# The last of 64 attention groups: values' product in two pairs of heads, output products in four PSUM banks

## The diff under test

Every group but the last runs as before. For the last group (63), the product with the values is computed in two passes of two heads each, 256 columns wide instead of 512, into the first halves of banks bK and bW, which no other work uses by then. The first pass waits for transposed units 0 to 2 (12 tiles, heads 0 and 1 need 10), the second for all five. Both splits are done in pairs of heads too. The four output products go to four banks: the two of the scores (`halves`), bQ and bO.

```diff
--- before.py
+++ after.py
+        LAST = GROUPS - 1
+        pair_bank = [bK[:, 0:2 * HD], bW[:, 0:2 * HD]]
+        last_bank = [halves[0], halves[1], bQ[:, :], bO[:, :]]
...
@@ TensorE @@
             turn(TURNS - 1, False, False)
-            turn(TURNS, False, False)
+
+            def last_values(i):
+
+                if i == 0:
+                    pe.wait_ge(kn_lo, GROUPS)
+                    pe.wait_ge(p_lo, UNITS * LAST + 3)
+                    pe.wait_ge(vn_split, GROUPS)
+                    pe.wait_ge(vc_split, GROUPS)
+                else:
+                    pe.wait_ge(qT_lo, GROUPS)
+                    pe.wait_ge(p_lo, UNITS * GROUPS)
+                for c in range(TILES):
+                    last = mm3(pair_bank[i], [vs[:, LAST % 2, a, c, :] for a in range(2)],
+                               [pt[:, a, 2 * i:2 * i + 2, c, :] for a in range(2)], c == 0, c == TILES - 1)
+                last.then_inc(pv_done, 1)
+
+            def last_out_proj(h):
+                pe.wait_ge(o_lo, LAST + h // 2 + 1)
+                if h < 2:
+                    pe.wait_ge(min_done, REP * GROUPS)
+                else:
+                    pe.wait_ge(added, REP * (LAST - 1) + h + 1)
+                mm3(last_bank[h], [ot[:, a, h, :] for a in range(2)],
+                    [part_of(woT, KVH - 1, a, h) for a in range(2)], True, True).then_inc(op_done, 1)
+
+            out_proj(TURNS, 0, 3, False, -2)
+            probs_T(TURNS, 0, 3, -1)
+            probs_T(TURNS, 0, 4, -1)
+            last_values(0)
+            last_values(1)
+            for h in range(REP):
+                last_out_proj(h)
@@ ScalarE @@
             turn(TURNS - 1, False, False)
-            turn(TURNS, False, False)
+
+            def last_o_hi(i):
+                act.wait_ge(pv_done, LAST + i + 1)
+                act.wait_ge(op_done, REP * LAST)
+                take(ot[:, 0, 2 * i:2 * i + 2, :].rearrange("p h n -> p (h n)"), pair_bank[i]).then_inc(o_hi, 1)
+
+            probs_hi(TURNS, 0, 3, -1)
+            probs_hi(TURNS, 0, 4, -1)
+            last_o_hi(0)
+            last_o_hi(1)
@@ VectorE @@
             turn(TURNS - 1)
-            turn(TURNS)
+
+            def last_o_lo(i):
+                dve.wait_ge(o_hi, LAST + i + 1)
+                rest(ot[:, 1, 2 * i:2 * i + 2, :].rearrange("p h n -> p (h n)"), pair_bank[i],
+                     ot[:, 0, 2 * i:2 * i + 2, :].rearrange("p h n -> p (h n)")).then_inc(o_lo, 1)
+
+            def last_add_out(h):
+                dve.wait_ge(op_done, REP * LAST + h + 1)
+                dve.wait_ge(rinv_ready, GROUPS)
+                dve.wait_ge(added, REP * LAST + h)
+                row = acc[:, LAST % ROWS, :]
+                nc.vector.scalar_tensor_tensor(row, last_bank[h], rinv[:, LAST % 2, h:h + 1], row,
+                                               ALU.mult, ALU.add).then_inc(added, 1)
+
+            probs_lo(TURNS, 0, 3, -1)
+            probs_lo(TURNS, 0, 4, -1)
+            add_out(TURNS, 0, 3, -2)
+            sum_inverses(TURNS, 0)
+            last_o_lo(0)
+            last_o_lo(1)
+            for h in range(REP):
+                last_add_out(h)
```

## The computation

```python
B, S, HID = (4, 128, 512)
D, HQ, HK = (128, 32, 8)
PAGES, PSIZE, NPP = (64, 32, 16)
...
q = _rope(q, pos)
k = _rope(k, pos)
...
scores = jnp.einsum('bqhd,bkhd->bhqk', q, k_all) * SCALE
scores = jnp.where(valid[:, None, None, :], scores, -1e+30)
probs = jax.nn.softmax(scores, axis=-1)
o = jnp.einsum('bhqk,bkhd->bqhd', probs, v_all)
o = o.reshape(bsz, seqlen, HQ * D)
return jnp.einsum('bse,de->bsd', o, Wo)
```

## Baseline

| | before |
|---|---|
| device time, median of 3 | 1137.94 us |
| the profiled execution's own time | 1137.47 us |
| its span in the profile | 1135.6 us |
| TensorE matmul busy | 1112.4 us (98%) |
| VectorE busy | 881.2 us (78%) |
| ScalarE busy | 731.1 us (64%) |
| granted TensorE clock, mean | 0.998 |
| `values` matmuls into bO | 3 x 320, 390 to 392 ns each |
| `add_out` on VectorE | 128 with bQ, mean 747 ns |
| store of a row, issue to landing | 2.7 us median |

### One profiled run, no edit

The page is one execution under the profiler, slowest core; times in us unless marked ns, Lnnn a source line. Parts: engine busy times, 40 slices in busy tenths (PEclk is TensorE's granted clock), DMA queues, the critical chain, the costliest instruction groups (busy, mean ns, idle before and its releaser), DMA issues.

```text
span 1135.6 us, 28860 instructions
## 1 busy us (share of the span) xinstructions
PE 1112.4 (98%) x6624; PEld 990.6 (87%) x6624; DVE 881.2 (78%) x1862; ACT 731.1 (64%) x1677; POOL 716.4 (63%) x894
## 2 busy tenths in 40 slices
PE   8889999999999999999999999999999999999996
PEld 7778988988998888898899889889988988998985
DVE  6567778777877887887787787778778877877885
ACT  5566666676666667666666666666666676666663
POOL 6655766676676666667667666766766676565550
PEclk9999999999999999999999999999999999999999
DMA  7655344444434444443443444444344444334320
GB/s 242 216 159 136 99 117 120 113 112 123 119 95 120 119 106 122 122 113 102 119 120 101 127 118 111 108 118 119 97 128 115 102 123 118 106 74 120 115 54 28
DMA packets 199625, 132.77 MB, mean 117 GB/s; under 512 B 153640, under 2 KB 157992, under 8 KB 199600
## 3 DMA queue, kind: packets, MB, share of 16 engines
q1 hardware_dynamic: 194048, 114.90, 36.9%
q0 software_dynamic: 5120, 16.78, 5.2%
q10 hardware_dynamic: 432, 0.80, 0.2%
HBM read 123.99 MB, written 8.40 MB: 117 GB/s over the span
## 4 chain that ended last, share of the span: by engine, by line
PE 93%; DVE 3%; ACT 1%; POOL 1%; issue 1%; DMA 0%; POOLq 0%; DVEq 0%; ACTq 0%
PE bT L571 12%; PE bO L415 9%; PE bO L416 9%; PE bO L417 9%; PE bQ L415 8%; PE bQ L417 8%; PE bQ L416 8%; PE two_banks L416 6%; PE two_banks L417 6%; PE two_banks L415 6%; PE bK L417 3%; PE bK L415 3%; PE bK L416 3%; PE bW L546 2%; DVE pt L979 1%
## 5 line engine op out<-in xcount | busy, mean ns | idle before, releaser
L687 ACT ACTIVATE pt<-bT 128x512 fp32r<-128x512 f32 x321 | 190.7, 595 | 200.5 <-PE bT L571 200.5
L1117 DVE CUSTOM_DVE_ANT_0 pr<-two_banks,mask,small 128x640 f32<-128x640 f32 x256 | 225.4, 880 | 55.1 <-PE two_banks L417 53.2
L979 DVE TENSOR_TENSOR pt<-bT,pt 128x512 fp32r<-128x512 f32 x321 | 220.2, 687 | 44.1 <-ACT pt L687 38.7
L824 ACT ACTIVATE pr<-pr,small 128x640 f32<-128x640 f32 x256 | 211.3, 825 | 6.8 <-DVE small L1117 6.8
L1422 POOL TENSOR_SCALAR small<-small 128x1 f32<-128x1 f32 x64 | 15.1, 236 | 250.8 <-ACT kwork L817 250.6
L571 PE MATMUL bT<-ident,pr 128*128 128x128 f32 x1280 | 171.4, 273 | 1.0 <-DVE pt L979 1.0
L415 PE MATMUL two_banks<-kT,qT 128*128 128x320 f32 x512 | 163.0, 318 | 2.4 <-DVE qT L979 1.5
L416 PE MATMUL two_banks<-kT,qT 128*128 128x320 f32 x512 | 158.0, 309 | 0.0
L417 PE MATMUL two_banks<-kT,qT 128*128 128x320 f32 x512 | 157.7, 308 | 0.0
L571 PEld LDWEIGHTS bT<-ident,pr 128*128 128x128 f32 x1280 | 147.0, 140 | 10.2 <-DVE pt L979 1.3
L415 PE MATMUL bO<-pt,vs 128*128 128x512 f32 x320 | 125.3, 392 | 2.9 <-DVE acc L1139 2.9
(11 more groups left out here) (257 smaller groups left out, 2842.7 us busy)
## 6 DMA issues: line engine op xcount, KB each, us to landing
xs<-xT_scratch SPq DMA_DIRECT2D x62, 512.0 KB, 4.5
kraw<-in_kc SPq DMA_DIRECT2D x1024, 16.0 KB
mask<-mask_scratch SPq DMA_DIRECT2D x64, 256.0 KB, 3.7
rope<-rope_scratch SPq DMA_DIRECT2D x62, 256.0 KB, 3.9
wraw<-in_wo SPq DMA_DIRECT2D x31, 256.0 KB, 2.6
wraw<-in_wq SPq DMA_DIRECT2D x28, 256.0 KB, 2.6
wraw<-in_wkv SPq DMA_DIRECT2D x28, 128.0 KB, 2.3
out<-acc SPq DMA_DIRECT2D x8, 256.0 KB, 2.7
```

The lines of the kernel that those rows point to most:

```text
L687: return nc.scalar.activation(dst, src, ACT.Copy)
L824: nc.scalar.activation(pr[:, h, :], pr[:, h, :], ACT.Exp, bias=mins[:, h:h + 1], scale=-1.0, accum_out=sums[:, m, h:h + 1]).then_inc(exp_d ...
L979: return nc.vector.tensor_tensor(dst, src, hi.bitcast(FP32), ALU.subtract)
L1117: nc.vector.tensor_tensor_reduce(out=pr[:, h, :].rearrange("p (a n) -> p a n", a=2), in0=bS, in1=mask[:, m, :].rearrange("p (a n) -> p a n ...
```

## Timing with the edit

New time over old: 0.9959, so close to no change.

The changed kernel takes 1133.73 us (median of 7 runs, 1133.3 to 1134.02), the kernel before 1137.70 us in the same comparison (7 runs, 1137.16 to 1139.52). The ratio is 0.9959, 95% interval 0.9950 to 0.9968: 4.0 us or 0.41% faster.

What follows compares the result with a forecast made beforehand. The drain was taken as a chain, its end bound by VectorE: splits done at 1125.4 plus 3.4 us of adds put the last add near 1128.8, 4.0 us sooner than 1132.80. Forecast 1133.9 us, between 1132.6 and 1135.6.

Steps and rivals of the forecast that it cites:

- What bounds the drain: Drain after the last turn: no engine full, a chain; TensorE waits 2.22 us for bank bO before the values' product.
- The first pass starts at about 1120.8: Last group's values' product: first pass starts behind the transposes, takes 1.8 us to 1122.6, when the last remainder is written.
- A 256-column product paces at 0.12 us: TensorE's narrow values' matmuls in the drain: 0.12 us each, so fifteen take 1.8 us.
- The second pass ends near 1124.5: Drain after the first pass: second pass ends near 1124.5, copy 0.38 us, half split about 0.45 us, reaching 1125.4.
- The output product of head 0 costs nothing: Drain, before the adds: head 0's output product runs during the second pass's end, copy and half split.
- With four banks the adds follow each other at 0.88 us: VectorE's last adds: 3 x 0.88 + 0.75 = 3.4 us, with VectorE rather than TensorE's 0.7 us products bounding the end.
- The last add ends near 1128.8: End of the drain: last add ends near 1128.8 instead of 1132.80, 4.0 us sooner.
- The strongest way to the other side: Values' passes: narrow matmuls cost full 0.283 us, thirty take 8.5 us; end 0.7 us later, 1138.6 us; chance of slower 0.03.

## Afterwards

### Why the prediction was right

The main cause: the last group's drain, from the start of its last eight transposes to the end of the last add, is a chain of single dependent steps. It takes 8.92 us instead of 12.82, 3.90 us less, and working in pairs of heads, which takes steps off that chain, is worth 3.22 us of it. The first pass of the values' product runs while the last transposed units are still copied and split (1.75 us), the first output product runs beside the second pair's copy and split (1.13 us), and the copy and the split behind the last pass are half as wide, which with the slightly longer passes against it leaves 0.34 us. The idle banks bring the other 0.68 us.

Counted in each kernel from the start of its last eight transposes, in us:

| | last values matmul starts | last split starts | first add starts | last add ends |
|---|---|---|---|---|
| before | 6.58 | 7.64 | 9.38 | 12.82 |
| idle banks only: one whole product, four output banks | 5.94 | 6.99 | 8.74 | 12.14 |
| and in pairs, the first pass held until all units are split | 6.20 | 6.94 | 7.28 | 10.67 |
| and the first pass started on three units: the changed kernel | 4.45 | 5.18 | 5.52 | 8.92 |
| the changed kernel with its output products held behind both splits | 4.45 | 5.18 | 6.65 | 10.05 |

The first four rows are steps from the kernel before to the changed one, 0.68, 1.47 and 1.75 us, and they add up to the 3.90 us without a rest. Of the 1.47 us, the last row gives 1.13 to the output product. The 0.34 us left fit the records: copy and split take 0.38 and 0.42 us instead of 0.60 and 0.69 (0.49 us less), the last matmul's record is 0.11 us shorter, and two narrow passes stream 0.26 us longer than one wide one. That division of the 1.47 us assumes that the output product is worth the same with a late first pass as with an early one, which no run tested.

- *What bounds the drain: a chain, with a 2.22 us wait for bank bO before the values' product.* Right. With a whole product in an idle bank and four output banks, but no pairs, the kernel took 1137.13 us and its drain was only 0.68 us shorter. The wait fell from 2.22 to 1.60 us, as behind the bank stands the wait for the last remainders of the probabilities: in the kernel before these end at 1122.54, 0.71 us ahead of the product's start at 1123.25.
- *The first pass starts at about 1120.8 and is done when those remainders are.* Right: it starts at 1120.70, its last matmul starts at 1122.44 and the remainders end at 1122.45. With the first pass held until the last unit is split the kernel took 1135.68 us, and its drain was 1.75 us longer.
- *A 256-column product paces at 0.12 us.* Right: nine matmuls from 1121.13 to 1122.20, 0.119 us each, as the 256-column products of the keys and values had shown in this kernel. The Trainium skill, page "TensorE: Matmul & The Clock Gate", section "Back-to-back issue gap", gives N / 2.4 + 2.5 ns for a single gap at the full clock and calls 131 ns the sustained pace at 512 columns. An estimate from that formula is 109 ns for 256 columns and 216 ns for 512. The trace is near the formula (0.119 and 0.23 us, granted clock 1.00) and not near the 131 ns; the measurement decides.
- *The second pass ends near 1124.5, the half copy takes 0.38 us, the half split an estimated 0.45 us, the adds begin at 1125.4.* Measured: 1124.64, 0.38 us, 0.42 us, 1125.42. That the start of the adds fits to 0.02 us is luck: the pass ended 0.14 us later than forecast, while the half split was 0.03 us shorter, the first add starts 0.08 us before the split's recorded end, and the unchanged part arrived 0.08 us earlier.
- *The output product of head 0 costs nothing, as it runs meanwhile.* Right: with the output products of heads 0 and 1 held behind both splits the kernel took 1134.82 us and the first add started 1.13 us later, counted from the last transposes.
- *With four banks the adds follow each other at 0.88 us, 3.4 us in all.* The size is right (1125.42 to 1128.82), but the pace isn't owed to the four banks. With the output products back in two banks the kernel took 1133.91 us, and the last add ended 0.10 us later against the transposes. The kernel before already needed just 3.44 us from its first add (1129.36) to the end of its last (1132.80).
- *The last add ends near 1128.8, 4.0 us sooner.* Measured 1128.82, 3.98 us sooner, of which 0.08 us is the earlier arrival of the unchanged part. The time, 1133.73 us, is 0.2 us under the predicted 1133.9, which was counted from 1137.94 us; in the comparison the kernel before took 1137.70 us.
- *The strongest way to the other side, narrow matmuls that don't overlap (1138.6 us).* It didn't happen: a record lasts 0.28 us and the next one starts 0.12 us after its start.

### What to carry to other kernels

At the end of a pipelined kernel nothing covers the latency of the last item, so the gain here comes from cutting that item in two and starting the first half on inputs that are there already, not from making any engine work less. Cut along the dimension that becomes ready in order (here heads, 12 of 20 transposed tiles suffice for two of four heads). A spare bank helps only as far as the next wait behind it: it took 0.6 us off a 2.22 us wait for the values, and the two more banks for the outputs brought 0.10 us, as a product of 0.97 us is only that much longer than the 0.88 us step of the add that it runs beside.

### What the runs showed of the hardware that was not expected

VectorE's last adds of 512 columns start 0.88 us apart, and each waits for the semaphore of the one before. The add ahead of them, of the same size, is followed after 0.65 us by a reciprocal that has no such wait (1122.37 to 1123.02 in the changed kernel). If the wait were the whole difference, three such steps would be 0.7 us of the drain, an estimate from these two intervals. The Trainium skill, page "VectorE: DVE Perf Modes", section "The DRAIN you can't avoid", says of a chain of copies that "the semaphore costs nothing extra here". This trace shows 0.13 us between one dependent add's recorded end and the next one's start. But the two followers are different instructions, and no run here took the wait alone away, so its share stays open.

The profiled executions reached the drain up to 0.96 us apart, with the same code before it. The order of arrival follows the mean granted clock of TensorE in two early stretches of the same profiles:

| | clock, 30 to 60 us | clock, 60 to 90 us | last eight transposes start |
|---|---|---|---|
| the first pass held | 1.00 | 1.00 | 1119.82 |
| the changed kernel | 0.94 | 1.00 | 1119.90 |
| the kernel before | 0.94 | 1.00 | 1119.98 |
| no pairs | 0.94 | 1.00 | 1120.17 |
| two output banks | 0.94 | 0.94 | 1120.76 |
| the output products held | 0.94 | 0.94 | 1120.78 |

A clock of 0.94 in both stretches goes with the latest arrivals, and 1.00 in both with the earliest; that the clock is the cause of the whole difference isn't shown. Effects of 0.1 to 1 us at the end of such a kernel are therefore read from the trace, counted from a fixed point ahead of the change, and confirmed by the medians.
